# Layer-1 FFN of a two-layer transformer block: the scatter issued ahead of the gather, and the gather held for the gated matmuls

### Which function is being tuned?

```python
xn = _layernorm(x)
x = x + L0_attn(xn) + L0_ffn(xn)
xn = _layernorm(x)
x = x + L1_attn(xn) + L1_ffn(xn)

def L1_ffn(x):                                  # E, H, F, K = 8, 128, 256, 2
    topv, topi = top_k(x @ Wgate + bgate, K)
    combine = sum(one_hot(topi, E) * softmax(topv)[..., None])
    x1, x2 = x @ W1[e] + b1, x @ W2[e] + b2     # for every expert e
    z = x1 * x2
    g = z @ Wg + bg
    o = g * sigmoid(g) * (z @ Wl + bl)
    y = o @ W3 + b3
    return sum(combine * y)
```

### What does the change do?

In GpSimd's loop, the scatter of tile i-3 is issued ahead of the gather of tile i+3, and from i = 2 the gather also waits until the gated matmuls of tile i-2 are done (`t_g` at i-1). Nothing else differs.

```diff
             for i in range(3):
                 gather(i)
             for i in range(J1 + 3):
+                if i >= 3:
+                    pool.wait_ge(t_ysb, i - 2)
+                    scatter(i - 3)
                 if i + 3 < J1:
                     if i:
                         pool.wait_ge(t_x, i)
+                    if i >= 2:
+                        pool.wait_ge(t_g, i - 1)
                     gather(i + 3)
-                if i >= 3:
-                    pool.wait_ge(t_ysb, i - 2)
-                    scatter(i - 3)
```

### What did one profiled run look like?

The page is one execution under the profiler, slowest core; times in us unless marked ns, Lnnn a source line. Parts: engine busy times, 40 slices in busy tenths (PEclk is TensorE's granted clock), DMA queues, the critical chain, the costliest instruction groups (busy, mean ns, idle before and its releaser), DMA issues.

```text
span 459.3 us, 9452 instructions
## 1 busy us (share of the span) xinstructions
PE 381.0 (83%) x2684; PEld 335.5 (73%) x2704; DVE 250.1 (54%) x795; ACT 167.8 (37%) x455; POOL 206.2 (45%) x259
## 2 busy tenths in 40 slices
PE   1978878899899978998859995789999999999800
PEld 0657768697799977887627654689999999999800
DVE  5318687675511347768773789834444444344414
ACT  1514223343555533433304231244434444444322
POOL 9256180879455377163003001324555565564321
PEclk9959889999899999999999998899999999999955
DMA  8770000010154003000003034028888988888163
GB/s 267 223 234 0 1 1 2 0 47 10 37 183 145 1 25 93 0 1 2 0 0 93 1 118 160 25 72 252 273 274 257 280 280 263 283 273 267 39 174 112
DMA packets 35262, 54.76 MB, mean 119 GB/s; under 512 B 4096, under 2 KB 21824, under 8 KB 35232
## 3 DMA queue, kind: packets, MB, share of 16 engines
q1 hardware_dynamic: 31392, 46.12, 33.0%
q0 software_dynamic: 3840, 8.26, 5.4%
HBM read 46.57 MB, written 7.80 MB: 118 GB/s over the span
## 4 chain that ended last, share of the span: by engine, by line
PE 54%; DVE 20%; issue 9%; POOL 6%; DMA 3%; DVEq 3%; ACT 2%; ACTq 1%; SPq 1%; POOLq 0%
PE bank L1211 12%; PE bank L1199 7%; PE bank L955 5%; PE bank L917 4%; DVE shared L1415 3%; PE bank L1011 3%; POOL shared L481 3%; POOL shared L477 2%; PE bank L939 2%; DVE rmax L1402 2%; PE bank L997 2%; PE bank L1220 2%; DVEq L171 2%; PE bank L927 2%; PE bank L892 2%
## 5 line engine op out<-in xcount | busy, mean ns | idle before, releaser
L1211 PE MATMUL bank<-kf,shared 128*128 128x128 f32 x624 | 76.0, 275 | 0.0
L1211 PEld LDWEIGHTS bank<-kf,shared 128*128 128x128 f32 x624 | 72.8, 192 | 0.0
L559 POOL DMA_INDIRECT y_rows<-rows,to x39 | 38.4, 985 | 52.6 <-DVE rows L1658 50.4
L1402 DVE TENSOR_REDUCE rmax<-bank 128x8 f32<-128x512 f32 (+2 forms) x48 | 30.2, 630 | 53.0 <-PE bank L917 30.5
L955 PEld LDWEIGHTS bank<-shared 128*128 128x128 f32 x344 | 45.3, 195 | 13.5 <-issue 11.5
L955 PE MATMUL bank<-shared 128*128 128x128 f32 x344 | 47.6, 280 | 6.6 <-DVE remn L1442 6.6
L553 POOL DMA_INDIRECT rows<-xn_rows,from x39 | 38.1, 977 | 31.8 <-DVEq L1350 11.4
L1651 DVE SCALAR_TENSOR_TENSOR aT<-bank,bcol,at 128x128 f32<-128x128 f32 x78 | 23.8, 346 | 40.1 <-ACT at L792 40.1
L1199 PE MATMUL bank<-xtT,shared 128*128 128x128 f32 x312 | 42.7, 280 | 2.3 <-DVE kf L1643 0.9
L1643 DVE SCALAR_TENSOR_TENSOR kf<-bank,bcol,kexp 128x128 f32<-128x128 f32 x78 | 23.8, 346 | 32.6 <-ACT kexp L779 26.6
L1199 PEld LDWEIGHTS bank<-xtT,shared 128*128 128x128 f32 x312 | 37.9, 191 | 4.8 <-issue 3.1
(11 more groups left out here) (229 smaller groups left out, 710.4 us busy)
## 6 DMA issues: line engine op xcount, KB each, us to landing
shared<-in_w1s SPq DMA_DIRECT2D x39, 512.0 KB, 4.8
shared<-in_w1s SPq DMA_DIRECT2D x39, 256.0 KB, 4.1
we<-in_we SPq DMA_DIRECT2D x8, 514.0 KB, 3.4
xn_rows<-xn SPq DMA_DIRECT2D x8, 256.0 KB, 2.6
xn<-y_rows SPq DMA_DIRECT2D x8, 256.0 KB, 3.7
x<-in_x SPq DMA_DIRECT2D x4, 256.0 KB, 3.8
y_rows<-qe POOLq DMA_DIRECT2D x4, 256.0 KB, 5.7
w1s<-in_w1s SPq DMA_DIRECT2D x2, 512.0 KB, 8.3
```

The costliest lines, as they stand in the source:

```text
L559: pool.indirect_dma_start(out=y1_rows, in_=ysb[:, i % 4, :], in_offset=None, out_offset=bass.IndirectOffsetOnAxis(ap=to1[:, i:i + 1].bitca ...
L1211: mm = pe.matmul(bank[(1, 3)[(k - 1) % 2]][:, P * f:P * f + P], wglb[:, (k - 1) % 4, 2 * F1 * a + P * f:2 * F1 * a + P * f + P], zT2[:, (k ...
L1402: dve.tensor_reduce(rmax[:, g % 2, :], s3, X, ALU.max).then_inc(s_max, 1)
```

### How long did it take before?

| | before |
|---|---|
| median of 3 runs | 462.46 us |
| the profiled execution's own time | 461.16 us |
| its span | 459.3 us |
| TensorE busy | 381.0 us (83%) |
| VectorE busy | 250.1 us (54%) |
| ScalarE busy | 167.8 us (37%) |
| GpSimd busy | 206.2 us (45%) |
| mean granted TensorE clock | 0.943 |

### What was expected?

TensorE was taken to set the pace in the layer-1 FFN, with gathers now landing barely in time. Stalls of 0.05 to 0.15 us on about 33 turns gave 462.5 + 3.3 = 465.8 us, range 462.2 to 470.0.

### Did it help?

Run time went up by 1.0%.

| | before | after |
|---|---|---|
| median of 10 runs each | 461.73 us (459.38 to 462.62) | 466.55 us (463.72 to 467.37) |
| ratio to before, 95% interval | | 1.0105 (1.0082 to 1.0127) |
| span of the profiled execution | 459.3 us | 465.7 us |
| first to last transpose of the FFN loop (37 intervals) | 303.19 to 426.52: 123.33 us | 302.82 to 432.40: 129.58 us |

The kernel became 4.8 us slower (0.0105 x 461.73). The "before" runs here include seven more than the three told of above. The profiled executions are 6.4 us apart in span, more than the medians: the one of the changed kernel took 467.57 us, more than any of the ten timed runs. 6.25 us of these 6.4 lie between the first and the last transpose of the layer-1 loop. What follows is about that loop.

The account below looks back on a forecast made before the run.

Parts of the forecast that it names:

- round trip: Layer-1 FFN loop, transpose through y, scatter, gather to transpose three turns on: 3.49 + 0.55 + 1.29 + 4.4 = 9.73 us, against 9.87.
- The added wait costs nothing: GpSimd's new wait for the gated matmuls is free: in this stretch they end before VectorE writes y of the same turn.
- Nobody profits from earlier scatters: Scatters that queued behind a gather go some tenths of a us earlier, which nobody waits for.
- How large, and on which turns: Layer-1 FFN loop: 0.05 to 0.15 us on each of about 33 turns, 3.3 us in all, nothing after the loop.
- the way from a transpose to the y that releases the scatter: First term of the round trip, from TensorE's transpose to VectorE's y: 3.49 us.
- the landing: Gathered rows land 4.1 to 5.2 us after issue, median 4.4; the slowest would hold TensorE for 0.66 us.
- A tight ring on the other turns: Layer-1 FFN loop: a stalled TensorE also delays the next y, so the round trip feeds back, on about 33 turns.
- the slack of 0.14 us: What remains of a whole turn's slack between a gather's median landing and its transpose in the new order.

### Why was the prediction right, and where it was not?

**The cause.** The change made the kernel 4.8 us slower because gathered rows now reach TensorE late. GpSimd issues both the gathers and the scatters in one order. Before, the gather of tile i+3 stood behind the scatter of tile i-4; with the scatter first, it stands behind that of tile i-3, one turn of 3.3 us later. TensorE did not wait for gathers once before; in the changed kernel it waits eight times, 7.1 us in all at the transposes' weight loads, and the loop's transposes span 129.58 us in place of 123.33. With the scatter issued first and the added wait left out, the kernel took 466.03 us, as slow as the changed one (466.55). With y awaited as in the change but the gather issued ahead of the scatter, which takes 1.3 us out of the trip (landings were some 0.9 us shorter there as well), it took 462.13 us: all of the loss back. With the gather held for a still later event it took 475.01 us.

**The mechanism.** The prediction named a round trip: transpose, y, scatter, gather, landing, transpose three turns on, 9.73 us for the usual trip against 9.87 us of turns. That was right, and so was the direction. It forecast 465.8 us, and 466.55 us were measured. The rise is further off than the total: 3.3 us forecast, 4.8 us measured. The forecast started from 462.5 us, the median of three runs, where ten runs gave 461.73.

**The added wait costs nothing.** Right: with the wait alone in the order of before, the kernel took 461.13 us, ratio 0.9992 (0.9972 to 1.0012).

**Nobody profits from earlier scatters.** Right as far as the runs go: no kernel here was faster than before beyond its interval.

**How large, and on which turns.** This step was off. The prediction put 0.05 to 0.15 us on each of about 33 turns, 3.3 us in all; that such a sum comes near the measured rise is partly luck. The loss comes in eight stalls instead, one for each lap of four turns, each 0.32 to 1.16 us at the matmul, 5.6 us in sum. Two terms were mis-sized. The first is the way from a transpose to the y that releases the scatter. It was read from one turn, 3.49 us, and taken for all. Once a lap it is 4.25 us; of the 0.76 us more, 0.48 are a stretch in which VectorE stands before that y with no wait shown. The profile of before already showed it in its timeline (the transpose at 342.56 us, its turn's y at 346.80, and the same again at 356.00 and 360.25). On that turn the trip is 9.73 + 0.76 = 10.49 us, over the 10.09 us of its three turns (3.24 + 3.61 + 3.24), and the rows are late by some 0.4 us with a usual landing and by over 1 us with a slow one of 5.2. The second is the landing: the prediction reckoned with the median of 4.4 us, but on the eight stalled tiles 4.85 us passed on average from issue to transpose. With 4.4 us eight stalls would make some 3.4 us of waiting; 7.1 us were measured, so about half is landings slower than the median. With only the gathers of that place in the lap in the new order, the kernel took 465.77 us (ratio 1.0116, 1.0074 to 1.0157), the whole loss.

**A tight ring on the other turns.** Partly right. With those gathers put back and the other three in four in the new order, the kernel was still slower, 463.65 us, ratio 1.0027 (1.0002 to 1.0052), with most of its stalls on another place in the lap, where the trip has 0.1 to 0.2 us to spare. So the slack of 0.14 us that the prediction named exists, but in the profile of the changed kernel the larger stall once a lap covers it. With the added wait left out, two of the eight stalls did fall there, on tiles 18 and 22.

**What stays open.** Why VectorE stands 0.48 us before one y in four is only argued: in the kernel's text the first turn of each lap reads three expert numbers into registers, where the others read one. No run took these reads away. The kernels with only some gathers in the new place also issue two gathers back to back once a lap, which blurs the split between the two places a little. Why some landings are slow, and why they differ from kernel to kernel, no run shows.

### What carries over to other kernels?

When one engine issues both the loads and the stores of a pipeline, an issue order is a buffer depth: moving a load behind one more store takes a whole turn of prefetch away, and what is left must be counted up to the landing of the data and not to the end of the issuing instruction. Count it on every turn of the loop's lap and with the slowest landing: here the usual turn just fitted, and the one irregular turn in four made the loss, half of it through landings slower than the median. If the wait in front of a store must also precede a load, issue the load first; that alone gave the loss back here.

### What did the runs show of the hardware that was not expected?

The landing of one gather of 128 rows (64 KB) depends on where it stands. In the changed kernel the one issued at 300.7 us landed after 3.0 us, with a DMA share of 0.07 from 300 to 304 us; the one at 321.2 us took 5.2 us, with a share of 0.88 from 321 to 326 us. From 345 to 420 us landings took 4.1 to 5.2 us in the kernel before. GpSimd is busy for only 0.97 us of that. The Trainium skill, page "Perfetto Trace Analysis", section "DMA Instruction — SWDGE (GPSIMD)", says that the profiler's end of such an instruction is the end of descriptor generation and not of the movement; the 0.97 us beside a landing of 4.4 agree. The Trainium skill, page "DMA: Bandwidth & Descriptors", section "Anatomy of one DMA — SWDGE (gpsimd) path", gives 2.0 us plus the bytes over 436 GB/s for one DMA. By that page 64 KB are an estimate of 2.15 us; the landings here are 3.0 us at the quiet place above and 4.4 us at the median in the loop (the shortest in any of these traces is 2.4 us), so for a gather beside a stream of weights the measured landing is the one to use.

Landings also differ from kernel to kernel. From 345 to 425 us the median was 4.6 us in the changed kernel, 3.9 us with the added wait alone, 3.7 us with the gather ahead of the scatter and 3.5 us with the gather held for Silu. In the changed kernel every gather of this stretch starts 1.3 us behind the start of a scatter; in the other three most start 2 us or more behind it. That the scatter just ahead is what slows the gather is not shown: with the gather ahead of the scatter, some gathers start 1.3 us behind one too and landed after 3.4 to 4.2 us.

The stalls did not cost TensorE its clock. Over the loop, in the changed kernel (the columns are the stretch, its length, busy time of PE, PEld, DVE, ACT and POOL, the granted clock, the DMA share and GB/s):

```profile
302.00:433.00 131.00, 122.94 (x1063) 119.54 (x1064) 52.55 (x181) 53.56 (x186) 66.48 (x68) 1.00 0.80 245
```

The granted clock is 1.00, the level of 2.4 GHz, although TensorE is busy for 122.94 of 131 us and stands up to 1.16 us at once. In the kernel before it was 1.00 too, with 121.50 us busy in 124. The loss is waiting alone, with no clock lost on top.
